# First queries stacked straight from their part tiles, batch 1 prepared inside unit 0

### What does this kernel compute?

```python
# a: cross-attention over ctx, 16 heads of 16
q = layernorm(x) ; k = v = ctx
q, k, v = per-head products with Wq, Wk, Wv
attn = softmax(where(mask == 0, -1e20, q @ k.T) / sqrt(256))
x = x + tanh(g_xattn) * ((attn @ v) @ Wo.T + bo)
# b: on layernorm(x): rmsnorm, causal attention with rope (16 heads, 4 kv heads),
#    rmsnorm, softmax router to 2 of 8 experts, silu(h @ w1.T) * (h @ w3.T) @ w2
x = x + tanh(g_ffn) * b(layernorm(x))
```

### What does the change do?

- The first loads: the three first constants go ahead of mask and context, and ScalarE issues its fold constants and constant rows only after the first context has landed.
- Batch 0's queries are no longer spilled to DRAM and loaded back. 48 transfers (six slots for each of eight pairs of heads) copy them from the part tiles into the stack: pairs 0, 2, 4, 6 and 7 from SyncE, 1, 3 and 5 from ScalarE. TensorE waits for each pair at its step.
- Batch 0's keys of heads 0 to 3 go the same way, six transfers from SyncE and six from GpSimd; the others still pass through DRAM.
- Batch 0's bias row is stored and stacked at step 3 of the start.
- Batch 1's preparation moves from step 8 of the start to step 0 of unit 0, and other entries of unit 0 shift (batch 2's preparation from step 5 to 8, the constants from 2 to 4, batch 1's stack from 4 to 6).

```diff
...
@@ -286,11 +288,13 @@
 
             weights = [(n // 2 * 4 + n % 2 + 1, "weights", n) for n in range(E * NC // 2)]
             run(-1, beside((0, "fold_queries", 0), (0, "load_x", 0), (0, "load_context", 0), (0, "prep_a", 0),
-                           (3, "load_x", 1), (5, "load_context", 1), (5, "stack_a", 0), (0, "load_va", 0),
-                           (8, "spread_va", 0), (8, "prep_a", 1), (9, "fold_rest", 0)))
-            run(0, beside((2, "load_consts", 0), (13, "gates", 0), (0, "load_x", 2), (3, "load_context", 2),
-                          (5, "prep_a", 2), (4, "stack_a", 1), (9, "load_va", 1), (12, "load_x", 3),
-                          (14, "load_context", 3), (15, "empty_rows", 0)))
+                           (3, "first_bias", 0), (3, "load_x", 1), (3, "load_va", 0), (4, "first_keys", 0),
+                           (8, "stack_a", 0), (8, "load_context", 1), (8, "spread_va", 0), (9, "fold_rest", 0),
+                           *((9, "first_queries", low) for low in range(1, 6))))
+            run(0, beside((0, "first_queries", 6), (1, "first_queries", 7), (4, "load_consts", 0), (13, "gates", 0),
+                          (0, "prep_a", 1), (4, "load_x", 2), (7, "load_context", 2), (8, "prep_a", 2),
+                          (STACK_AT, "stack_a", 1), (9, "load_va", 1), (12, "load_x", 3), (14, "load_context", 3),
+                          (15, "empty_rows", 0)))
             run(1, beside((0, "prep_a", 3), (9, "load_va", 2), (0, "spread_va", 1), (STACK_AT, "stack_a", 2), (10, "end_a", 0)))
             run(2, beside((9, "load_va", 3), (0, "spread_va", 2), (0, "prep_b", 0), (STACK_AT, "stack_a", 3), (10, "end_a", 1)))
             run(3, beside((0, "spread_va", 3), (0, "prep_b", 1), (STACK_AT, "stack_b", 0), (10, "end_a", 2)))
@@ -343,6 +347,13 @@
             if value > 0:
                 eng.wait_ge(s, value)
 
+        def stack_first(eng, stack_t, parts, runs, low, done):
+
+            for slot, part, count, step in runs:
+                for n in range(count):
+                    eng.dma_start(stack_t[HD * (slot + n):HD * (slot + n + 1), NC * low:NC * (low + 1), :],
+                                  parts[low::P // HD, part + n * step, :, :]).then_inc(done, 16)
+
         class Chain:
 
             def __init__(self, eng, s, per):
@@ -368,11 +379,11 @@
             def load_context(b):
                 wait(sp, bias_row_done, b)
                 wait(sp, key_done, b)
-                sp.dma_start(mask_i, a["mask"][b].partition_broadcast(P)).then_inc(mask_in, 16)
-                sp.dma_start(ctx_t[:], a["ctx_t"][b]).then_inc(ctx_t_in, 16)
                 if b == 0:
                     for dst, name in first_consts:
                         sp.dma_start(dst, a[name]).then_inc(first_in, 16)
+                sp.dma_start(mask_i, a["mask"][b].partition_broadcast(P)).then_inc(mask_in, 16)
+                sp.dma_start(ctx_t[:], a["ctx_t"][b]).then_inc(ctx_t_in, 16)
 
             def spill(slots, parts, runs, done):
                 for slot, part, count, step in runs:
@@ -380,13 +391,37 @@
                           parts[:, part:part + 1, :, :].to_broadcast([parts.shape[0], count, parts.shape[2], S]))
                     sp.dma_start(slots[slot:slot + count].rearrange("i p c t -> p i c t"), of).then_inc(done, 16)
 
+            def spill_bias(b):
+                wait(sp, bias_row_done, b + 1)
+                sp.dma_start(bias_d[b].unsqueeze(0), mask_bias[:]).then_inc(bias_spilled, 16)
+
+            def stack_bias(b):
+                wait(sp, bias_spilled, (b + 1) * 16)
+                sp.dma_start(stacks(b)[1][MASK_ROW:MASK_ROW + 1, :, :],
+                             bias_d[b].unsqueeze(0).unsqueeze(0).to_broadcast([1, H, S])).then_inc(a_stacked, 16)
+
+            def first_bias(b):
+                spill_bias(0)
+                wait(sp, rows_set, 16 * len(constant_rows))
+                stack_bias(0)
+
+            def first_queries(low):
+                if low % 2 == 0 or low == H // NC - 1:
+                    stack_first(sp, stacks(0)[0], q_parts, Q_PARTS, low, first_queries_in[low])
+
             def prep_a_keys(b):
                 wait(sp, key_done, b + 1)
+                if b == 0:
+
+                    stack_first(sp, stacks(0)[1], key_parts, K_PARTS, 0, first_keys_in[0])
                 spill(ka_d[b], key_parts, K_PARTS, ka_spilled)
 
             def prep_a_queries(b):
-                wait(sp, bias_row_done, b + 1)
-                sp.dma_start(bias_d[b].unsqueeze(0), mask_bias[:]).then_inc(bias_spilled, 16)
+                if b == 0:
+                    wait(sp, qa2, NC)
+                    first_queries(0)
+                    return
+                spill_bias(b)
                 for c in range(NC):
                     wait(sp, qa2, b * NC + c + 1)
                     spill(qa_d[b, :, :, c:c + 1, :], q_parts[:, :, c:c + 1, :], Q_PARTS, qa_spilled)
@@ -403,21 +438,16 @@
                 else:
 
                     wait(sp, exp_done, (b - 1) * TILES)
-                stack(k_stack, ka_d[b], FIRST_HEADS if b == 0 else H, a_stacked)
+                if b == 0:
+                    stack(k_stack, ka_d[b], H - FIRST_HEADS, late_stacked, FIRST_HEADS)
+                else:
+                    stack(k_stack, ka_d[b], H, a_stacked)
 
             def stack_a_queries(b):
-                q_stack, k_stack = stacks(b)
-                wait(sp, bias_spilled, (b + 1) * 16)
-                sp.dma_start(k_stack[MASK_ROW:MASK_ROW + 1, :, :],
-                             bias_d[b].unsqueeze(0).unsqueeze(0).to_broadcast([1, H, S])).then_inc(a_stacked, 16)
-                wait(sp, qa_spilled, (b + 1) * NC * COPIES)
-                if b == 0:
-
-                    stack(q_stack, qa_d[b], FIRST_HEADS, a_stacked)
-                    stack(k_stack, ka_d[b], H - FIRST_HEADS, late_stacked, FIRST_HEADS)
-                    stack(q_stack, qa_d[b], H - FIRST_HEADS, late_stacked, FIRST_HEADS)
-                else:
-                    stack(q_stack, qa_d[b], H, a_stacked)
+                if b:
+                    stack_bias(b)
+                    wait(sp, qa_spilled, b * NC * COPIES)
+                    stack(stacks(b)[0], qa_d[b], H, a_stacked)
 
             def stack_b(b):
                 k_stack = stacks(B + b)[1]
...
@@ -553,6 +584,10 @@
                 wait(pool, bias_spilled, b * 16)
                 nc.gpsimd.tensor_scalar(mask_bias[:], keep[0:1, :], 1.0, -MASKED, ALU.subtract,
                                         ALU.mult).then_inc(bias_row_done, 1)
+
+            def first_keys(b):
+                wait(pool, key_done, 1)
+                stack_first(pool, stacks(0)[1], key_parts, K_PARTS, 1, first_keys_in[1])
 
             def prep_a_thirds(b):
                 if b == 0:
...
@@ -674,6 +709,7 @@
 
         @block.scalar
         def _(act):
+            act.wait_ge(ctx_t_in, 16)
             for dst, name in fold_consts:
                 act.dma_start(dst, a[name]).then_inc(fold_in, 16)
             for t, name in constant_rows:
@@ -701,6 +737,9 @@
                 def f(b):
                     if i == 0:
                         wait(act, ka_spilled, b * COPIES)
+                        if b == 1:
+                            wait(act, first_keys_in[0], PARTS * 16)
+                            wait(act, first_keys_in[1], PARTS * 16)
                     wait(act, (keys_masked, key_res_done)[i], b + 1)
                     nc.scalar.activation(key_parts[:, i, :, :], (ctx_t, key_res)[i][:], ACT.Copy).then_inc(key_rounded, 1)
                 return f
@@ -711,7 +750,10 @@
 
             def qa_part0(c):
                 def f(b):
-                    wait(act, qa_spilled, b * NC * COPIES)
+                    wait(act, qa_spilled, (b - 1) * NC * COPIES)
+                    if b == 1 and c == 0:
+                        for low in range(H // NC):
+                            wait(act, first_queries_in[low], PARTS * 16)
                     wait(act, qa_ps, b * NC + c + 1)
                     nc.scalar.activation(q_parts[:, 0, c, :], start_bank(b, c, 2)[:], ACT.Copy).then_inc(qa0, 1)
                 return f
@@ -722,11 +764,16 @@
                     nc.scalar.activation(q_parts[:, 1, c, :], q_res[:, c, :], ACT.Copy).then_inc(qa1, 1)
                 return f
 
+            def first_queries(low):
+                if low % 2 and low < H // NC - 1:
+                    wait(act, qa2, NC)
+                    stack_first(act, stacks(0)[0], q_parts, Q_PARTS, low, first_queries_in[low])
+
             def b_part0(i):
                 def f(b):
 
                     act.wait_ge(ka_spilled, B * COPIES)
-                    act.wait_ge(qa_spilled, B * NC * COPIES)
+                    act.wait_ge(qa_spilled, (B - 1) * NC * COPIES)
                     wait(act, b_spilled, b * 3 * COPIES)
                     act.wait_ge(roped_done, b * 3 + i + 1)
                     out, lhs = ((kb_parts[:, 0, :], roped[0:KVH * HD, 0, :]) if i == 0 else
...
```

(20 more changed lines are left out.)

### Where does the old version spend its time?

The page is one execution under the profiler, slowest core; times in us unless marked ns, Lnnn a source line. Parts: engine busy times, 40 slices in busy tenths (PEclk is TensorE's granted clock), DMA queues, the critical chain, the costliest instruction groups (busy, mean ns, idle before and its releaser), DMA issues. The chain is left out here.

```text
span 835.3 us, 13783 instructions
## 1 busy us (share of the span) xinstructions
PE 693.8 (83%) x4664; PEld 416.4 (50%) x4665; DVE 506.6 (61%) x950; ACT 419.2 (50%) x836; POOL 274.9 (33%) x362
## 2 busy tenths in 40 slices
PE   0466999789989989989898988773299999999992
PEld 0211222323323324545454544433299999999992
DVE  2356798499899888778776874634533333333330
ACT  1223878366666666656565664520344444444430
POOL 3333344122322312324211100201535555555542
PEclk9856999899999999989999998965599999999996
DMA  8799347512812512515755512511022223332321
GB/s 148 217 299 287 114 139 205 151 51 58 239 53 62 154 52 58 159 52 186 206 155 174 175 56 74 177 51 51 20 40 45 47 49 51 48 48 45 51 38 19
DMA packets 48284, 89.88 MB, mean 108 GB/s; under 512 B 9207, under 2 KB 33787, under 8 KB 47071
## 3 DMA queue, kind: packets, MB, share of 16 engines
q1 hardware_dynamic: 34346, 63.66, 26.6%
q0 software_dynamic: 10944, 22.97, 13.0%
q10 hardware_dynamic: 2948, 2.66, 1.2%
HBM read 54.86 MB, written 34.15 MB: 107 GB/s over the span
## 5 line engine op out<-in xcount | busy, mean ns | idle before, releaser
L770 ACT ACTIVATE probs<-score_k 128x512 f32<-128x512 f32 (+3 forms) x512 | 245.7, 512 | 176.1 <-PE score_k L1233 90.6
L1046 DVE TENSOR_REDUCE neg_max<-score_q 128x2 f32<-128x1024 f32 (+3 forms) x256 | 256.2, 1015 | 81.6 <-PE score_q L1216 46.0
L1229 PE MATMUL score_k<-w 99*128 99x512 bf16 (+3 forms) x384 | 139.4, 363 | 23.2 <-DMA w<-max_rows 18.8
L1213 PE MATMUL score_q<-w 97*128 97x512 bf16 (+3 forms) x384 | 141.4, 375 | 10.2 <-DVE neg_max L1046 9.7
L1455 PE MATMUL up<-h_t,up_weights 128*128 128x128 f32 x1248 | 147.7, 277 | 0.0
L1455 PEld LDWEIGHTS up<-h_t,up_weights 128*128 128x128 f32 x1248 | 144.6, 194 | 0.1
L1213 PEld LDWEIGHTS score_q<-w 97*128 97x128 bf16 x384 | 37.7, 100 | 115.3 <-DVE neg_max L1046 63.2
L1574 DVE TENSOR_TENSOR g_t<-up,silu 128x512 f32<-128x512 f32 x39 | 27.0, 691 | 102.8 <-ACT silu L1492 102.8
L1486 ACT ACTIVATE up_weights<-w 128x2048 f32 x39 | 74.4, 1911 | 14.7 <-issue 10.1
L1492 ACT ACTIVATE silu<-up 128x512 f32<-128x512 f32 x39 | 23.3, 597 | 112.2 <-PE up L1455 112.2
L1399 POOL DMA_INDIRECT out<-y,rows_o x39 | 62.6, 1604 | 49.2 <-DVE y L1580 48.3
(11 more groups left out here) (188 smaller groups left out, 820.5 us busy)
## 6 DMA issues: line engine op xcount, KB each, us to landing
w<-in_w POOLq DMA_DIRECT2D x24, 512.0 KB, 4.7
w<-ka_d SPq DMA_DIRECT2D x3, 1536.0 KB, 10.0
w<-qa_d SPq DMA_DIRECT2D x3, 1536.0 KB, 11.6
x<-in_x SPq DMA_DIRECT2D x8, 512.0 KB, 6.8
ka_d<-w SPq DMA_DIRECT2D x4, 768.0 KB, 3.7
qa_d<-w SPq DMA_DIRECT2D x8, 384.0 KB, 5.9
qb_d<-w SPq DMA_DIRECT2D x8, 384.0 KB, 3.3
w<-qb_d SPq DMA_DIRECT2D x2, 1536.0 KB
```

Of the source, the lines that this page charges most:

```text
L770: nc.scalar.activation(probs[:, e % PT_QUADS, i, q0:S], score_k[n % SK_BUFS][:, q0:S], ACT.Exp, scale=SCALE[is_b(cc)]).then_inc(exp_done, 1)
L1046: nc.vector.tensor_reduce(neg_max[:, h // GH, (h - 1) % GH * NT + t:h % GH * NT + t + 1:NT], score_q[pair % SQ_PAIRS][:, :, 0:width], AX.X ...
L1213: ins = nc.tensor.matmul(bank[:, 0:width], stacks(c)[0][0:ROWS_MAX, h, t * P:(t + 1) * P], stacks(c)[1][0:ROWS_MAX, kv(c, h), 0:width], st ...
L1229: ins = nc.tensor.matmul(score_k[n % SK_BUFS][:, q0:S], stacks(cc)[1][0:ROWS_EXP, kv(cc, h), kt * P:(kt + 1) * P], stacks(cc)[0][0:ROWS_EX ...
```

### How fast was the old version?

| | us |
|---|---|
| three runs: median (lowest to highest) | 838.62 (838.04 to 842.15) |
| the profiled execution, its own time | 837.1 |
| its span in the trace | 835.3 |
| busy in the span: PE, DVE, ACT, POOL | 693.8, 506.6, 419.2, 274.9 |

### Did it help?

Run time went up by 1.5%.

The changed kernel takes 853.06 us (847.59 to 853.65, 4 runs) against 839.27 (838.04 to 842.15) before. The ratio is 1.0151, 95% interval 1.0123 to 1.0178: slower, by 1.2 to 1.8%. The profiled execution took 852.71 us, its span is 850.9.

What follows compares the result with a forecast made beforehand. Up to the first exponential a chain of small steps and transfers was taken to bound the kernel, with no engine full. The terms -10 + 6 + 1 = -3 gave 835.5 us, range 824 to 846.

Steps and rivals of the forecast that it cites:

- the end moves with the first exponential: From the first exponential PE, DVE and ACT run closely packed, so the kernel's end was taken to shift with that moment.
- the first exponential near 65, 10 us earlier: Start of ScalarE's exponentials in unit 0: near 65 us instead of 74.81, entered as -10 in the sum.
- the strongest case for a slower kernel: Both new waits cost their full 6 us, first exponential only 6 us earlier: near 845 us; slower had chance 0.30.
- the first maxima were forecast for about 49 us: Unit 0: the first group's maxima end near 49 us, after VectorE stops for GpSimd's reciprocal root.
- their issue was priced at 10.8 us: ScalarE issues its constants after the first maxima, ahead of a copy TensorE waits for: 10.8 us, as before the change.
- the context landed near 40: Unit 0: the second context lands near 40 us; only then does GpSimd give the reciprocal root VectorE needs.
- First score near 33: Start of the kernel: without the first queries' round trip the first score starts near 33 us, about 20 earlier.
- six transfers, put at about 5 us: Direct transfers of a pair of heads' queries, landing about 5 us after the query parts.
- The gain ahead of the query parts, some 5 us: Start: only some 5 us gained, as ScalarE still issues ten transfers, about 5 us, before its first key copy.
- Waits for maximum rows behind query spills, two of 3 us: Unit 0, steps 7 and 15: query spills one step ahead of maximum rows, charged 3 us each, +6 in sum.
- 1 us for batch 1's work on busy engines: Batch 1's preparation, now inside unit 0, adds work to busy engines: charged +1 us.
- The constants as issue time alone: ScalarE's constant loads after the first maxima in unit 0 were charged as ScalarE's issue time, 10.8 us.

### Why was the prediction wrong?

It forecast 835.5 us, a little faster, and the kernel took 853.06, 1.5% slower. The forecast hung on the first exponential, the moment at which ScalarE takes up the first scores. For that it needs the first group's maximum rows, the row maxima that VectorE makes and that a small DMA carries over once per group of four steps. That moment was put 10 us earlier and came 1.9 later: 11.9 of the 17.6 us between forecast and measured time. The delays of that moment were named and made too short; a second cost of the constants, beside ScalarE's time, was not named, and one premise, that the end moves with the first exponential, did not hold.

- **The main cause is the place of the 18 constant loads.** Moved from step 2 to step 4 of unit 0, they lie on ScalarE between the first maxima and a copy that TensorE needs for batch 1's queries. With that one entry put back and all else of the change kept, the kernel took 839.91 us instead of 853.06, ratio to before 1.0009 (0.9981 to 1.0037).
- **The step that failed: "the first exponential near 65, 10 us earlier".** It came at 76.72, 1.9 later than before. Even the strongest case for a slower kernel had it 6 us earlier. Of the 11.7 us of the miss, 6.6 lie ahead of the constants: the first maxima were forecast for about 49 us, and ScalarE took them up at 55.64. Another 2.4 lie in the constants: their issue was priced at 10.8 us, its length before the change, and took 13.2, with TensorE waiting 12.24 us at its end. The last 2.7 lie in the steps around them, 5.2 us by the forecast and 7.9 in the trace.
- **Why the first maxima were late.** VectorE stopped for the reciprocal root, as forecast, but had it only at 51.29 us. GpSimd needs the second batch's mask and context first; the prediction had the context landed near 40, and GpSimd could take up the mask at 45.30. SyncE had issued it at 36.82, behind the first queries.
- **First score near 33:** it came at 37.57. SyncE held everything behind the bias row, which waits for the constant rows; ScalarE now sends those only after the first context, and SyncE waited 11.1 us for the last of them. The first pair of queries was issued at 30.49 us, 5.5 after its parts were ready, and its six transfers, put at about 5 us, took 7.1 from there to the first score. This chain is read from the trace; no run changed it.
- **The gain ahead of the query parts, some 5 us:** 7.0.
- **Waits for maximum rows behind query spills, two of 3 us:** 5.98 and 1.99 us, where before the same two groups waited not measurably and 0.58 us. With the 0.47 us that the third group waited before, such waits behind the first exponential grew by 6.9 us, so the charge of 6 was 1 short. With the spills of batch 1 put behind the second group's rows alone, which also brought batch 2's mask and context loads forward, the kernel took 845.96 us, 7 less than with the whole change.
- **1 us for batch 1's work on busy engines** was not measured alone. From the first exponential to the issue of the fourth group's rows the kernel took 49.1 us instead of 39.4. Waits for maximum rows explain 5.5 of the 9.7 us; the other 4 hold batch 1's work and matmuls at a lower clock, and were not taken apart.
- **The constants as issue time alone.** The prediction charged only ScalarE's time. Issued by GpSimd instead, they left the first exponential at 64.42, near the forecast, but the second group's rows were waited for 15.13 us and the kernel took 850.44. Batch 1's key stack, issued by SyncE, took 13.6 us to land there and 9.6 with the constants back at step 2. The Trainium skill, page "DMA: Bandwidth & Descriptors", section "Issuing engines are not separate DMA queues", says that transfers "will ultimately run on the same 16 DMA engines and interleave with each other, regardless of the engine that started them"; these two landing times agree with that.
- **Why the direct stacking brings nothing even with the constants put back.** The first exponential is then at 65.93 us, where it was forecast and 8.9 earlier than before, yet the kernel took 839.91 us and not 835.5: the fourth group's rows are 1.7 us late, after a wait of 7.36 us for the second group's. So the end does not move with the first exponential. Batch 1's spills and stacks, all issued by 70.0 us before the change, now stand in unit 0 among the maximum rows. Moving the spills behind the second group's rows as well gave 835.28 us (ratio 0.9959, 0.9931 to 0.9987); moving the 1.5 MB key stack back too freed the second group's rows (0.58 us) and held up the third group's (6.42 us), for 838.56. In these traces each order moves the wait. That the load of the stretch is what stays is argued from them: no run took traffic out.

What the move of the constants would cost in the kernel before, without batch 1 in unit 0, was not tried.

### What carries over to other kernels?

A transfer list can have two prices, the issuer's time and the load that it puts on the queues, and both are paid at the place where it is put: look for the engine that has nothing urgent and for the stretch in which the queues are empty, and find them in the same place. A lead won at the start can be lost again where the work that it displaces comes back in front of a small transfer that the main loop waits for. Before reordering, list for each engine what stands ahead of the next thing that another engine needs.

### What was not expected of the hardware?

The same issues took different times. The 18 constants took ScalarE 9.5 us from 50.41 on and 13.2 from 59.81 on, and within that a single small load was slow:

```profile
62.74 0.62 ACTq L722 DMA_DIRECT2D sin_k<-in_sin_k  x1
63.39 1.80 ACTq L722 DMA_DIRECT2D iota<-in_iota  x1
```

Before the change the load of `iota` took 0.63 us to issue, and all 18 took 10.8. Six query spills took SyncE 4.28 us from the first to the end of the last in the changed kernel, and 8.54 with the constants issued by GpSimd shortly before; one of these alone took 4.40. The share of busy DMA (sixteen engines are 1) in stretches of 10 us, first before the change, then after:

```profile
50.00:60.00 10.00, 6.77 (x14) 1.59 (x14) 6.92 (x7) 1.94 (x4) 4.00 (x6) 0.67 1.01 329
60.00:70.00 10.00, 6.87 (x14) 0.90 (x13) 8.78 (x10) 1.12 (x5) 0.00 (x0) 0.50 1.10 375
...
50.00:60.00 10.00, 4.37 (x14) 2.46 (x14) 7.74 (x9) 2.82 (x5) 5.82 (x5) 1.00 0.08 23
60.00:70.00 10.00, 0.60 (x2) 0.11 (x2) 3.14 (x3) 0.71 (x4) 1.51 (x1) 0.60 0.87 296
70.00:80.00 10.00, 6.02 (x12) 1.96 (x13) 2.54 (x3) 3.37 (x6) 0.00 (x0) 0.55 1.02 255
```

The columns are stretch, length, busy time of PE, PEld, DVE, ACT and POOL, granted clock, DMA share and GB/s. In the changed kernel the queues stand nearly empty (0.08) just before the constants and are full, or nearly, from then on; with the constants at step 2 the share of the stretch from 50 to 60 us was 0.79. But full queues alone do not explain the slow issues: before the change the share was higher still, 1.01 and 1.10, and the 18 went out faster than in 13.2 us. What slowed them stays open.

In the changed kernel the granted clock falls from 1.00 to 0.60 and 0.55, towards its level of 1.2 GHz (0.50 of 2.4), in the stretches in which TensorE waits; in the first of them it was busy for 0.60 us of 10. The score matmuls took 0.63 us each at 75.62 and 0.38 from 80.40 on, so the work right behind the wait ran slower too. The low clock is not the change's alone: before it, the clock from 60 to 70 us was 0.50 as well, with TensorE busy for 6.87 us.
